# Turning 13 row blocks with VectorE instead of TensorE in a fused four-layer graph network

**Trace summary.** The page is one execution under the profiler, slowest core; times in us unless marked ns, Lnnn a source line. Parts: engine busy times, 40 slices in busy tenths (PEclk is TensorE's granted clock), DMA queues, the critical chain, the costliest instruction groups (busy, mean ns, idle before and its releaser), DMA issues.

```text
span 1133.1 us, 12671 instructions
## 1 busy us (share of the span) xinstructions
PE 1111.4 (98%) x5132; PEld 924.2 (82%) x5132; DVE 728.0 (64%) x825; ACT 675.9 (60%) x670; POOL 0.7 (0%) x6
## 2 busy tenths in 40 slices
PE   5999999999999999999999999999999999999998
PEld 4778888888888888888888788888888888888887
DVE  7899766565655453877566375445457665548986
ACT  7785765676556665676566475663445444337564
POOL 0000000000000000000000000000000000000000
PEclk9999999999999999999999999999999999999999
DMA  9999798887798888868889787885645656558896
GB/s 355 388 361 368 271 340 315 316 331 278 300 335 318 323 316 322 331 252 303 287 325 323 278 309 281 310 314 197 206 183 214 251 190 219 192 180 323 327 344 230
DMA packets 56362, 328.70 MB, mean 290 GB/s; under 512 B 6256, under 2 KB 6512, under 8 KB 25072
## 3 DMA queue, kind: packets, MB, share of 16 engines
q1 hardware_dynamic: 56304, 327.90, 78.6%
HBM read 325.78 MB, written 2.10 MB: 289 GB/s over the span
## 4 chain that ended last, share of the span: by engine, by line
PE 86%; DVE 5%; DMA 5%; ACT 3%; issue 1%; SPq 0%; DVEq 0%; ACTq 0%
PE acc L796 27%; PE acc L792 27%; PE acc L793 27%; DVE a_low L578 4%; PE z L739 4%; DMA adj_row<-adj_rows 3%; ACT a_high L502 2%; DMA raw<-adj_blocks 1%; PE turned L726 1%; ACT u L535 1%; PE z L750 1%; DVE g_low L655 0%; ACT adj_row L509 0%; DVE x L683 0%; DVE stats L618 0%
## 5 line engine op out<-in xcount | busy, mean ns | idle before, releaser
L578 DVE TENSOR_TENSOR a_low<-raw,a_high 128x2048 fp32r<-128x2048 f32 x244 | 557.4, 2289 | 300.9 <-ACT a_high L502 300.0
L502 ACT ACTIVATE a_high<-raw 128x2048 fp32r<-128x2048 f32 x244 | 466.3, 1914 | 306.0 <-PE acc L796 281.4
L792 PE MATMUL acc<-a_high,g_high 128*128 128x512 f32 x1532 | 604.4, 395 | 13.5 <-DVE g_low L655 13.5
L796 PE MATMUL acc<-a_low,g_high 128*128 128x512 f32 x1532 | 598.7, 391 | 2.0 <-DVE a_low L578 2.0
L793 PE MATMUL acc<-a_high,g_low 128*128 128x512 f32 x1532 | 597.9, 390 | 0.0
L792 PEld LDWEIGHTS acc<-a_high,g_high 128*128 128x128 f32 x1532 | 288.8, 189 | 70.7 <-DVE g_low L655 13.5
L796 PEld LDWEIGHTS acc<-a_low,g_high 128*128 128x128 f32 x1532 | 288.5, 188 | 65.8 <-DVE a_low L578 5.4
L793 PEld LDWEIGHTS acc<-a_high,g_low 128*128 128x128 f32 x1532 | 288.8, 189 | 57.8
L509 ACT ACTIVATE adj_row<-adj_row 128x1024 f32<-128x1024 f32 x128 | 134.4, 1051 | 58.3 <-DMA adj_row<-adj_rows 57.5
L739 PEld LDWEIGHTS z<-w,y 128*128 128x128 f32 x380 | 50.1, 193 | 7.0 <-ACT y L516 2.8
L739 PE MATMUL z<-w,y 128*128 128x128 f32 x380 | 51.1, 278 | 2.3 <-ACT y L516 2.0
(11 more groups left out here) (43 smaller groups left out, 139.8 us busy)
## 6 DMA issues: line engine op xcount, KB each, us to landing
raw<-adj_blocks SPq DMA_DIRECT2D x244, 1024.0 KB, 6.5
adj_row<-adj_rows SPq DMA_DIRECT2D x128, 512.0 KB, 6.7
x<-x_t SPq DMA_DIRECT2D x8, 256.0 KB, 7.2
out_t<-x SPq DMA_DIRECT2D x7, 256.0 KB, 7.1
w<-weights SPq DMA_DIRECT2D x1, 448.0 KB, 7.1
b<-biases SPq DMA_DIRECT2D x1, 256.0 KB, 9.4
out_t<-x SPq DMA_DIRECT2D x2, 128.0 KB, 1.7
```

Of the source, the lines that this page charges most:

```text
L502: nc.scalar.activation(a_high[:, l % SPLIT_SLOTS, :], raw[:, l % RAW_SLOTS, :], ACT.Copy).then_inc(high_split, 1)
L578: nc.vector.tensor_tensor(a_low[:, l % SPLIT_SLOTS, :], raw[:, l % RAW_SLOTS, :], a_high[:, l % SPLIT_SLOTS, :].bitcast(F32), ALU.subtract ...
L792: nc.tensor.matmul(out, g_high[p % 2][:, g_at], high, start=first and k == 0, stop=False)
L796: step = nc.tensor.matmul(out, g_high[p % 2][:, g_at], low, start=False, stop=last and k == KT - 1)
```

**Starting point.**

- time, median of 3 runs (lowest to highest): 1131.2 us (1129.91 to 1132.6)
- the profiled execution's own time: 1134.87 us
- its span in the profile: 1133.1 us
- TensorE matmul busy (PE): 1111.4 us, 98%
- VectorE busy (DVE): 728.0 us, 64%
- ScalarE busy (ACT): 675.9 us, 60%
- DMA, mean rate: 290 GB/s

**Reference program.**

```python
h = relu(layernorm(x)); x = x + relu(adj @ (h @ W) + bias)                # layer 1
h = relu(layernorm(x))                                                    # layer 2
h = relu(adj @ (h @ W1) + b1); x = x + relu(adj @ (h @ W2) + b2)
h = relu(layernorm(x))                                                    # layer 3, Chebyshev, K = 3
T1 = adj @ h; T2 = 2 * (adj @ T1) - h
x = x + h @ K0 + T1 @ K1 + T2 @ K2 + bias
h = relu(layernorm(x)); x = x + (adj @ h) / rowsum(adj) @ W               # layer 4
```

**Modification.** The kept input of layer 3 (eight row blocks) and the row blocks 1 to 5, in the order of its rows, of the fourth product are turned by VectorE: `nc.vector.transpose` works on squares of 32 x 32, so a row block takes four steps `turn0` to `turn3` of four instructions each, every one over 32 partitions and four squares of 32 columns, from SBUF to SBUF. The kept input is then passed through the Relu in place; the fourth product's blocks go to a new SBUF buffer `spread`. The other three blocks of the fourth product still go through TensorE, now with `turned` to themselves. The assumed schedule changes with it: later due times for the kept branch and the additions of p = 2 and 3 (`LATER`), a head start of 400 ns in the ranking for steps of the last row block of each product (`URGENT`, `PROMPT`), and the two additions to `x` in either order (`kept_first`).

```diff
@@ -118,9 +119,14 @@
 NORM = [("stats", "DVE", 880, "residual"), ("aggregate", "DVE", 400, "stats"), ("deviation", "ACT", 290, "aggregate"),
         ("normalize", "DVE", 1300, "deviation"), ("high", "ACT", 620, "normalize"), ("low", "DVE", 690, "high")]
 FRONT = [("evacuate", "ANY", 690, None), ("post", "PE", 900, "evacuate")]
-KEEP = [("transpose", "PE", 440, "normalize"), ("keep", "ACT", 620, "transpose"), ("post_kept", "PE", 900, "keep"),
+TURNS = [f"turn{a}" for a in range(P // SQUARE)]
+KEEP = [*((turn, "DVE", 1000, "normalize") for turn in TURNS), ("keep", "ACT", 620, TURNS[-1]),
+        ("post_kept", "PE", 900, "keep"),
         ("add_kept", "DVE", 1380, "post_kept")]
 BIAS = [("bias", "DVE", 690, "post"), ("residual", "DVE", 690, "bias")]
+SPREAD = {(3, row_at(3, i)) for i in range(1, BLOCKS - 2)}
+SPREAD_STEPS = [FRONT[0], *((turn, "DVE", 1000, "evacuate") for turn in TURNS), ("high", "ACT", 620, TURNS[-1]),
+                ("low", "DVE", 690, "high"), FRONT[1], ("add", "DVE", 690, "post")]
 FOLLOW = {
     START: [("stats", "DVE", 880, None), *NORM[1:3], ("scale", "DVE", 320, "deviation"),
             ("normalize", "ACT", 1540, "scale"), *NORM[4:]],
...
@@ -134,8 +140,14 @@
 }
 QUARTER, LOAD, HIGH, LOW, SAVE, DEGREE, DEGREE_LOAD, LATENCY = 681, 2900, 1920, 2290, 590, 1260, 1900, 150
 SHARED = {"z": {"post", "post_kept"}, "turned": {"transpose"}}
-RELEASE = {"z": {"bias", "add", "divide", "add_kept"}, "turned": {"keep", "low"}}
+RELEASE = {"z": {"bias", "add", "divide", "add_kept"}, "turned": {"low"}}
+LATER, PATIENCE = 50000, 400
 DEGREE_FIRST, DEGREE_EVERY = 36, 2.45
+
+
+
+URGENT = {(p, row_at(p, BLOCKS - 1)) for p in range(PRODUCTS - 1)}
+PROMPT = {"evacuate", "bias", "residual", "add", *(step for step, *_ in NORM)}
 
 
 def engine_orders():
...
@@ -185,20 +197,20 @@
     for n, (p, r) in enumerate(ENDED):
         if p == START:
             work(("x", r, 0), "DMA", 800, {("x", ENDED[n - 1][1], 0) if n else None}, step_due(first_use[0, r]) - 24000 if n else 0)
-        names = [f[0] for f in FOLLOW[p]]
+        follow = SPREAD_STEPS if (p, r) in SPREAD else FOLLOW[p]
         if p < 5 and (p + 1, r) in first_use:
             goal = step_due(first_use[p + 1, r]) - (8000 if p == START else 0)
         else:
             goal = step_due(GROUPS[p, r, "m"][-1]) + 12000
         back = {}
-        for step, e, ns, _ in reversed(FOLLOW[p]):
+        for step, e, ns, _ in reversed(follow):
             end = step_due(GROUPS[p, r, "m"][-1] + 1) if p != START else -9000
-            if step in ("add", "add_kept", "post_kept", "keep", "transpose") and p in (2, 3):
-                back[step] = end + 12000
+            if step in ("add", "add_kept", "post_kept", "keep", "transpose") and p in (2, 3) or step in TURNS and p == 2:
+                back[step] = end + LATER
             else:
                 goal -= 1.5 * ns + 2 * LATENCY
                 back[step] = goal
-        for step, e, ns, source in FOLLOW[p]:
+        for step, e, ns, source in follow:
             before = {(source, p, r)} if source else {("x", r, 0)} if p == START else {
                 ("tile", GROUPS[p, r, "m"][-1], KT - 1), ("save", p, r) if (p, r) in PARTIAL else None}
             if e == "ANY":
...
@@ -211,8 +223,18 @@
                 q, row = ENDED[n - 2]
                 before.add(("low", q, row))
                 if q == 2:
-                    before.add(("transpose", q, row))
-            if step == "add" and p == 3:
+                    before.add((TURNS[-1], q, row))
+            if step in TURNS[1:]:
+                before.add((TURNS[TURNS.index(step) - 1], p, r))
+            if step == TURNS[0] and p == 2:
+                before.add(("low", p, r))
+            if step == "evacuate" and n >= 2 and ENDED[n - 2] in SPREAD:
+                before.add((TURNS[-1], *ENDED[n - 2]))
+            if step == TURNS[0] and ENDED[n - 1] in SPREAD:
+                before.add(("low", *ENDED[n - 1]))
+            if step == TURNS[0] and ENDED[n - 1][0] == 2:
+                before.add(("post_kept", *ENDED[n - 1]))
+            if step == "add" and p == 4:
                 before.add(("add_kept", 2, r))
             if step in latest:
                 before.add(latest[step])
...
@@ -243,11 +265,12 @@
             if step in ("bias", "add_kept") and len(t_users) > 1 and t_users[-2] not in t_read:
                 continue
             start = max(free[e], when + (0 if step in ("tile", "load", "x", "small", "degree_load") else LATENCY))
-            rank = (start, -1 if e == "PE" and step != "tile" else due[key])
+            rank = (start - (PATIENCE if key[1:] in URGENT and step in PROMPT else 0), -1 if e == "PE" and step != "tile" else due[key])
             if best is None or rank < best[0]:
                 best = rank, key
-        (start, _), key = best
+        _, key = best
         e, step = engine[key], key[0]
+        start = max(free[e], ready[key] + (0 if step in ("tile", "load", "x", "small", "degree_load") else LATENCY))
         free[e] = start + cost[key]
         end = free[e] + (2000 if e == "DMA" else 0)
         for what in held:
...
@@ -513,6 +548,8 @@
                 act.wait_ge(block_used, GROUPS[p, r, "m"][-1] + ((p, r) != FINAL))
                 if last := before(p, r):
                     act.wait_ge(posted, PLACE["PE"]["post", *last])
+                    if last in SPREAD:
+                        act.wait_ge(spread_turned, spread_count(*last))
                 nc.scalar.activation(y[:, parity(p, r), :], acc_bank((p, r, "m")),
                                      ACT.Copy).then_inc(y_copied, 1)
 
...
@@ -541,6 +578,9 @@
                 if p == 1:
                     act.wait_ge(biased, PLACE["DVE"]["bias", p, r])
                     step = nc.scalar.activation(out, t_of("bias", p, r), ACT.Relu)
+                elif (p, r) in SPREAD:
+                    act.wait_ge(spread_turned, spread_count(p, r))
+                    step = nc.scalar.activation(out, spread[:], ACT.Copy)
                 elif p == 3:
                     act.wait_ge(transposed, PLACE["PE"]["transpose", p, r])
                     step = nc.scalar.activation(out, turned[:], ACT.Copy)
...
@@ -553,10 +593,8 @@
                 step.then_inc(g_high_ready, 1)
 
             def keep(p, r):
-                act.wait_ge(transposed, PLACE["PE"]["transpose", p, r])
-                if PLACE["ACT"]["keep", p, r] > 1:
-                    act.wait_ge(kept_posted, PLACE["ACT"]["keep", p, r] - 1)
-                nc.scalar.activation(kept[:], turned[:], ACT.Relu).then_inc(kept_ready, 1)
+                act.wait_ge(kept_turned, len(TURNS) * PLACE["ACT"]["keep", p, r])
+                nc.scalar.activation(kept[:], kept[:], ACT.Relu).then_inc(kept_ready, 1)
 
             steps = dict(split_high=split_high, degree=degree, evacuate=evacuate, save=save,
                          deviation=deviation, normalize=normalize, high=high, keep=keep)
...
@@ -645,11 +683,36 @@
                                                    ALU.subtract, ALU.mult)
                 step.then_inc(normalized, 1)
 
+            def turn(a):
+
+
+                def turn_part(p, r):
+                    if p == 3:
+                        wait_y(dve, p, r)
+                        last = ENDED[ENDED.index((p, r)) - 1]
+                        if a == 0 and last in SPREAD:
+                            dve.wait_ge(g_ready, PLACE["DVE"]["low", *last])
+                        for b in range(P // SQUARE):
+                            here, there = (slice(k * SQUARE, (k + 1) * SQUARE) for k in (b, a))
+                            step = nc.vector.transpose(subs(spread[:])[there, :, here],
+                                                       subs(y[:, parity(p, r), :])[here, :, there])
+                        step.then_inc(spread_turned, 1)
+                        return
+                    n = PLACE["DVE"][TURNS[0], p, r]
+                    dve.wait_ge(normalized, PLACE["DVE"]["normalize", p, r])
+                    if a == 0 and n > 1:
+                        dve.wait_ge(kept_posted, n - 1)
+                    for b in range(P // SQUARE):
+                        here, there = (slice(k * SQUARE, (k + 1) * SQUARE) for k in (b, a))
+                        step = nc.vector.transpose(subs(kept[:])[there, :, here], subs(u[:, parity(p, r), :])[here, :, there])
+                    step.then_inc(kept_turned, 1)
+                return turn_part
+
             def low(p, r):
                 dve.wait_ge(g_high_ready, PLACE["ACT"]["high", p, r])
                 out, half = columns(g_low[(p + 1) % 2], r), columns(g_high[(p + 1) % 2], r).bitcast(F32)
                 if p == 3:
-                    step = nc.vector.tensor_tensor(out, turned[:], half, ALU.subtract)
+                    step = nc.vector.tensor_tensor(out, (spread if (p, r) in SPREAD else turned)[:], half, ALU.subtract)
                 else:
```

(41 more changed lines are left out.)

**After the run.** The edit hardly moved the run time (-0.39%).

The changed kernel takes 1126.94 us (median of 7 runs, 1125.5 to 1128.91) against 1131.88 us of the kernel before on the same chip: a ratio of 0.9961, 95% interval 0.9951 to 0.9971, so 4.9 us or 0.4% less. The profiled execution took 1125.5 us, its span is 1123.7 us.

What follows compares the result with a forecast made beforehand. The prediction took TensorE to set the pace between 480 and 840 us. From 1131.2 us it subtracted 5.7 us for 13 turned blocks and 0.3 us for the ranking, giving 1125.2 us, range 1120.5 to 1131.5 us.

Steps and rivals of the forecast that it cites:

- The TensorE term: Third and fourth products: each turned block costs TensorE 0.44 us; taking 13 away saves 5.7 us on the path.
- The load on VectorE: At most 343 ns per small transpose, 5.5 us per block; third product 158 of 180 us, fourth adds 27 to 93.
- that fits, and it stays off the path: VectorE's added turning, 44 and 27 us, delays nothing while adjacency splits keep their lead of up to four slots.
- the fourth product's blocks hand on their result later: Middle row blocks of the fourth product: result some 5 us later than through TensorE, absorbed by the order of blocks.
- The ranking: Last row block of each product: altered ranking takes back about 0.3 of 3.0 us TensorE idle in the first stretch.
- The way to the other side: VectorE's in-order queue delays low halves or splits, 1 us per 13 blocks: 1138.5 us; slower by over 0.2%: chance 0.10.
- less small new waits: Unsized deduction for new waits, stated beside the 0.3 us gain from the altered ranking of each product's last row block.

**Why the prediction came out as it did.**

The forecast was 1125.2 us, 6.0 us less than before: 5.7 us of TensorE time for the 13 turned blocks and 0.3 us for the new order. The measured time is 1126.94 us, 4.9 us less than before.

The main cause of the gain: TensorE was the pace setter, and 13 turned row blocks left it. With 52 transposes of a constant put back on TensorE, everything else as in the changed kernel, the time was 1131.34 us against 1126.94 us, and the ratio to the kernel before 1.0004 against 0.9961: without that TensorE time nothing is left of the gain.

**The TensorE term, right.** The forecast took 0.44 us for a turned block from the distance between starts and 13 x 0.44 = 5.7 us for all. Putting the blocks back cost 4.4 us by the medians and 4.9 us by the ratios, within the runs' uncertainty of 5.7. In the trace the 13 blocks delay the next large matmul by 5.6 us in all; over 1 us of it comes back because TensorE then waits less for VectorE, and 4.4 us are lost. The Trainium skill, "VectorE: DVE Perf Modes", section "Rules for kernel authors", advises TensorE for a transpose of 128 x 128 where PSUM can take the result. Here PSUM could, and the measurement goes the other way by 4.9 us, because VectorE had idle time (64% busy) and TensorE next to none (98%).

**The load on VectorE, right; that it is free, wrong.** The forecast had at most 343 ns per small transpose and VectorE busy for 158 of the 180 us of the third product; the trace has 302 to 303 ns and 153.57 us. The step that failed is "that fits, and it stays off the path". With the 208 transposes replaced by a quarter as many copies the kernel took 1122.98 us instead of 1126.94: they cost 3.3 us (ratios) to 4.0 us (medians). They don't delay the splits of the adjacency, whose lead of up to four blocks over TensorE was what the forecast looked at: TensorE waits 1.6 us in all for these in the changed kernel and 2.3 us with the copies. They make VectorE late for short steps that empty the PSUM bank of the small products, and TensorE waits for these: 1.08 us in one case behind 2.5 us of transposes. A share of 85% says that the work fits, not that it is in nobody's way. That the fourth product's blocks hand on their result later was absorbed, as forecast: TensorE is busy for 139.94 of the 140 us from 700 us on.

**The ranking, mis-sized.** The forecast counted 0.3 us for the new order. With TensorE still turning, the new order alone gave 1130.57 us, ratio 0.9998: nothing that can be measured. But with VectorE turning it decides the sign: without the 400 ns head start for the last row block the kernel took 1134.92 us, 7.1 us (ratios) to 8.0 us (medians) more, and slower than before. Five splits instead of one then stood in the chain that makes the next product's last input; TensorE waited 5.39 us for it once and ran at a granted clock of 0.70 over the 10 us behind the wait, 3.0 us more.

**The way to the other side.** The forecast's strongest rival was 1138.5 us, if VectorE's load made low halves or splits late and each of the 13 blocks cost TensorE 1 us. Late low halves occur without the head start, at 1134.3 to 1134.9 us (old and new due times), but as one long wait of 3.58 or 5.39 us and a stretch at the lower clock behind it. With the old due times the cause is the order and not the load: the wait of 3.6 us is there with the transposes thinned as well, at 1130.65 us, 7.0 to 7.7 us above the thinned kernel with the new order. With the late ones five splits, and no transpose, stand in the chain that TensorE waits for.

**The balance, partly luck.** With its turning all but free on VectorE the change would give 0.0068 x 1131.6 = 7.7 us (interval 6.0 to 9.4), where the forecast summed 6.0; VectorE takes 3.3 to 4.0 us back, for which the forecast had only an unsized "less small new waits". The right price beside its own 6.0 us would have left 2.0 to 2.7 us, further from the measured 4.9 than the 6.0 was: the forecast stood near it partly because the missing price met a gain that came out larger than the sum. Whether the gain without VectorE's price is really larger than 6.0 us is not shown. Between the same two large matmuls, at 476 and 832 us in the changed kernel, the trace with the copies is 6.0 us shorter than that of TensorE turning under the new order, and the changed kernel's is 2.7 us shorter, as the terms would have it; but these are single executions.

**What to carry to other kernels.**

Where TensorE sets the pace, work moved off it pays about what the distances between its starts say, if the engine that takes it has time; then look not only at that engine's share but at which short steps behind the new work give back a PSUM bank or make the next input. In a static order, moved work needs the ranking to be looked at again: the late due times and the head start for the chain that hands one product to the next were together worth nothing that could be measured before the move, and the head start alone 7 to 8 us after it. An order fixed ahead of time by assumed costs stays as it is when the work turns out shorter: with the transposes thinned, the wait of 3.6 us under the old ranking was still there.

**What the runs showed of the hardware.**

- A VectorE transpose over 32 partitions and four squares of 32 float32 columns takes 302 to 303 ns, so a 128 x 512 block turned wholly takes 16 x 0.303 = 4.8 us of VectorE against 0.44 us of TensorE: eleven times as long, and still a gain here.
- A single wait of TensorE costs more than its length. After 5.39 us of idle time the large matmuls started 0.43 us apart instead of 0.23, with a granted clock of 0.50 (the window from 664 to 667 us), and after a wait of 2.0 us in the profiled execution of the kernel before there was such a stretch as well (0.91 over 20 us); the waits of up to 1.1 us in the changed kernel did not lower the clock (1.00 in all its windows). The Trainium skill, "TensorE: Matmul & The Clock Gate", section "What's actually happening", has the same two levels, 1.2 GHz for an engine that was idle and 2.4 GHz for a busy one. The trace agrees on the slower level, with starts nearly twice as far apart behind the wait.
